# Expert output rows sent back to their tokens through device memory, and a second expert stage written out with six weight buffers

### Which function is being tuned?

```python
# layer 0, H = 512, FF = 2048
top_idx = jnp.argmax(gate_logits, axis=-1)
for e in range(8):
    mask = (top_idx == e)[..., None].astype(x.dtype)
    h = jax.nn.relu(jnp.einsum('bsd,df->bsf', x, w1[e]) + b1[e])
    y = jnp.einsum('bsf,fd->bsd', h, w2[e]) + b2[e]
    out = out + mask * y
...
# layer 1, H = 512, I = 256
rw = jax.nn.sigmoid(top_v)
for e in range(8):
    mask = (sel == e).astype(x.dtype)
    xs = x * (rw * mask)[:, None]
    g = xs @ w_gate[e].T
    u = xs @ w_up[e].T
    out = out + u * jax.nn.silu(g) @ w_down[e].T
...
x = x + _L0_ffn_ref(_layernorm(x, axis=-1), ...)
...
x = x + _L1_ffn_ref(_layernorm(x, axis=-1), ...)
```

### What does the change do?

- `combine` is kept for the last tile of the first stage and the last two of the second. The output of the other tiles is copied from PSUM to SBUF (`rows_out`) and stored over the tile's rows in `tokens_at` (`store_rows`). GpSimd then gathers each token's row from there (`rows_to_tokens`, four indirect DMAs a stage) into `xn`, and VectorE adds it to X (`add_rows`). A token whose slot is in a tile that went through `combine` reads the block of zeros behind the tiles.
- X is no longer put into the PSUM banks by an identity product. VectorE adds the banks to X at the end of each stage, where ScalarE (or both engines) copied them before.
- The second expert stage is written out in place of a loop. It has six weight buffers for two, reads all ten tiles of rows at once into buffers of their own, and alternates PSUM banks and the buffers of the hidden units. TensorE does the down product of a tile after the gate and up products of the next.

```diff
-            def token_rows(l, t):
+            def store_rows(l, t):
+                wait_in_loop(y_written[l], t + 2)
+                dst = tokens_at[l].rearrange("(t p) d -> t p d", p=P)
...
+                sp.dma_start(dst, y_out).then_inc(y_stored[l], 16)
...
             for n in range(2):
-                sp.wait_ge(down_done, n + 1)
+                small_loads(n, n)
+            tiles3.wait_ready(sp, ("o4", B - 1))
+            for n in range(2, NF):
                 small_loads(n, n)
...
+            all_rows(1, 2, 16)
+            all_rows(2, 5, 64)
+            all_rows(5, TILES, 160)
+            for t in range(BACK[1]):
                 sp.wait_ge(down_done, t + 1)
...
+                store_rows(1, t)
+            for b in range(B):
+                sp.wait_ge(x_added, B + b + 1)
                 sp.dma_start(out[b], X[:, b]).then_inc(stored, 16)
...
+            def rows_to_tokens(l):
+                pool.wait_ge(scattered[l], 16 * B)
+                pool.wait_ge(back_known[l], 1)
+                pool.wait_ge(y_stored[l], 16 + BACK[l] * 16)
+                for b in range(B):
+                    pool.indirect_dma_start(xn[:, b], None, tokens_at[l],
+                                            bass.IndirectOffsetOnAxis(ap=back_int[:, b:b + 1], axis=0))\
+                        .then_inc(rows_back[l], 16)
...
+            def rows_out(l, t):
+                dve.wait_ge(y_stored[l], t * 16 + 16)
+                dve.tensor_copy(y_out, ps[:, 2]).then_inc(y_written[l], 1)
...
+            def add_rows(l):
+                dve.wait_ge(rows_back[l], 16 * B)
+                for b in range(B):
+                    ins = dve.tensor_tensor(X[:, b], X[:, b], xn[:, b], ALU.add)
+                last_step(ins)
...
-            with dve.Fori(0, TILES) as t:
-                split_quarter(t, 0)
-                split_quarter(t, 1)
-                next_put(0, t)
-                split_quarter(t, 2)
-                split_quarter(t, 3)
+            with dve.Fori(0, BACK[0]) as t:
+                for q in range(4):
+                    split_quarter(t, q)
                 dve.wait_ge(quarter_done, t * 4 + 8)
-                tile_output(0, t)
+                rows_out(0, t)
+            for q in range(4):
+                split_quarter(BACK[0], q)
+            add_rows(0)
+            dve.wait_ge(quarter_done, BACK[0] * 4 + 8)
+            tile_output(0, 0)
+            dve.wait_ge(combined[0], 1)
+            dve.wait_ge(dve_step, steps[0])
+            for b in range(B):
+                dve.tensor_tensor(X[:, b], ps[:, 4 + b], X[:, b], ALU.add).then_inc(x_added, 1)
...
+            for t in range(TILES + 1):
+                if t < TILES:
+                    gated_units(t)
+                if t >= 1:
+                    dve.wait_ge(down_done, t)
+                    if t - 1 < BACK[1]:
+                        rows_out(1, t - 1)
+                    else:
+                        tile_output(1, t - 1 - BACK[1])
+            add_rows(1)
+            dve.wait_ge(combined[1], TILES - BACK[1])
...
             for b in range(B):
-                pe.matmul(ps[:, 4 + b], ident[:], X[:, b], start=True, stop=False)
-                pe.matmul(ps[:, 4 + b], onehotT[:, b * P:(b + 1) * P], b2, start=False, stop=True)
+                pe.matmul(ps[:, 4 + b], onehotT[:, b * P:(b + 1) * P], b2, start=True, stop=True)
...
-                    if q == 0:
-                        combine(0, t)
                     project(t, q)
-            combine(0, TILES)
+            combine(0, 0, False)
...
-            for b in range(B):
-                pe.matmul(ps[:, 4 + b], ident[:], X[:, b], start=True, stop=True)
...
+            for t in range(TILES):
+                gate_up(t)
+                if t + 1 < TILES:
+                    turn_tokens(1, t + 1)
+                if t >= 1:
+                    down(t - 1)
+            combine(1, 0, True)
+            down(TILES - 1)
+            combine(1, 1, False)
```

More of the change, by code:

```diff
@@ L229, in build @@
         pick = part(39, B, P)
-        put = overlay("put", 40 * 2 * KB, [P, T], F32R)
+        BACK = (TILES - 1, TILES - 2)
+        puts = [overlay(f"put{n}", at * 2 * KB, [P, T], F32R) for n, at in enumerate((40, 36))]
+        y_out = part(35, D)
         y_hi = overlay("y_hi", 41 * 2 * KB, [P, D], F32R)
@@ L237, in build @@
         zeros = overlay("zeros", 84 * KB, [P, D])
+        back_row = overlay("back_row", 182 * KB + 256, [P, 3, B])
+        back_int = overlay("back_int", 182 * KB + 384, [P, B], mybir.dt.int32)
         slot_int = overlay("slot_int", 182 * KB + 128, [P, B], mybir.dt.int32)
@@ L251, in build @@
         ident_r = overlay("ident_r", 179 * KB + 512, [P, P], F32R)
[L253 to L257, removed]
+        NF = 6
+        wg = [part(at, KD, I1) for at in (17, 48, 0, 6, 56, 62)]
+        wu = [part(at, KD, I1) for at in (19, 50, 2, 8, 58, 64)]
+        wd = [part(at, IB, D) for at in (21, 52, 4, 10, 60, 66)]
+        ROWS_AT = (27, 28, 29, 30, 31, 32, 33, 34, 44, 45)
+        rows_of = [None] + [part(at, D) for at in ROWS_AT]
+        sgF = [part(at, IB, P)[:] for at in (25, 26)]
+        huF = [part(at, IB, P)[:] for at in (12, 13)]
         ps = ctx.enter_context(nc.psum_tensor("ps", [P, 8, 512], F32))
@@ L274, in build @@
         var_ready = [sem(f"var_ready{n}") for n in range(6)]
-        std_ready = [sem(f"std_ready{n}") for n in range(6)]
+        std_ready = sem("std_ready")
         xn_ready = [sem(f"xn_ready{n}") for n in range(6)]
@@ L286, in build @@
         masks_made = sem("masks_made")
-        pool_step = sem("pool_step")
         q_ready = sem("q_ready")
@@ L338, in build @@
         put_ready = [sem("put_ready0"), sem("put_ready1")]
-        tile_step = [sem("tile_step0"), sem("tile_step1")]
         gathered = [sem("gathered0"), sem("gathered1")]
@@ L351, in build @@
         combined = [sem("combined0"), sem("combined1")]
-        x_copied = sem("x_copied")
-        out_copied = [sem("out_copied_act"), sem("out_copied_dve")]
+        y_stored = [sem("y_stored0"), sem("y_stored1")]
+        back_known = [sem("back_known0"), sem("back_known1")]
+        rows_back = [sem("rows_back0"), sem("rows_back1")]
+        x_added = sem("x_added")
         mask_rounded = sem("mask_rounded")
@@ L362, in build @@
         row0_written = sem("row0_written")
-        wF_loaded = [sem("wF_loaded0"), sem("wF_loaded1")]
+        wF_loaded = [sem(f"wF_loaded{n}") for n in range(NF)]
         choice_ready = sem("choice_ready")
@@ L548, in _, with token_rows @@
                 sp.dma_start(dst, a[src]).then_inc(wD_loaded, 16)
-            def token_rows(l, t):
-                wait_in_loop(gathered[l], t)
-                src = tokens_at[l].rearrange("(t p) d -> t p d", p=P)
+            def token_rows(t):
+                wait_in_loop(gathered[0], t)
+                src = tokens_at[0].rearrange("(t p) d -> t p d", p=P)
                 src = src[t] if isinstance(t, int) else src[bass.ds(t, 1)].rearrange("o p d -> (o p) d")
-                sp.dma_start(rows_in, src).then_inc(rows_in_loaded[l], 16)
+                sp.dma_start(rows_in, src).then_inc(rows_in_loaded[0], 16)
+            def store_rows(l, t):
+                wait_in_loop(y_written[l], t + 2)
+                dst = tokens_at[l].rearrange("(t p) d -> t p d", p=P)
+                dst = dst[t] if isinstance(t, int) else dst[bass.ds(t, 1)].rearrange("o p d -> (o p) d")
+                sp.dma_start(dst, y_out).then_inc(y_stored[l], 16)
             def tile_loads(t, e):
-                token_rows(0, t)
+                token_rows(t)
                 for q in range(4):
@@ L562, in tile_loads @@
                     quarter_loads(e, q)
+                store_rows(0, t - 1)
             sp.wait_ge(scattered[0], 16 * B)
@@ L570, in _ @@
                 tile_loads(t, sp.value_load(expert_int[0:1, bass.ds(t - E, 1)], min_val=0, max_val=E - 1))
-            token_rows(0, TILES)
+            token_rows(TILES)
             sp.wait_ge(quarter_done, 4 * TILES + 4)
@@ L590, in _, with all_rows @@
             tiles3.wait_read(sp, "slot_row")
[L591 to L599, removed]
-                sp.wait_ge(down_done, t + 1)
-                small_loads(t % 2, sp.value_load(expert_int[0:1, t - E:t - E + 1], min_val=0, max_val=E - 1))
-            token_rows(1, TILES)
+            def all_rows(lo, hi, so_far):
+                for t in range(lo, hi):
+                    sp.dma_start(rows_of[t], tokens_at[1].rearrange("(t p) d -> t p d", p=P)[t])\
+                      .then_inc(rows_in_loaded[1], 16)
+                sp.wait_ge(rows_in_loaded[1], so_far)
+            all_rows(1, 2, 16)
+            all_rows(2, 5, 64)
+            all_rows(5, TILES, 160)
+            for t in range(BACK[1]):
+                sp.wait_ge(down_done, t + 1)
+                e = t + NF
+                if e == E:
+                    sp.wait_ge(experts_known[1], 1)
+                if e < TILES:
```

(147 more changed lines are left out.)

### Where does the old version spend its time?

How to read it: one execution, slowest core, us unless ns; L and a number is a source line. 1 busy time by engine, 2 the same in 40 slices (tenths; PEclk the granted TensorE clock), 3 DMA queues, 4 the chain that set the end, 5 groups by cost and what they waited for, 6 DMA issues and landing times.

```text
span 1558.5 us, 26045 instructions
## 1 busy us (share of the span) xinstructions
PE 1456.5 (93%) x10532; PEld 1126.8 (72%) x10532; DVE 785.3 (50%) x1244; ACT 591.2 (38%) x1098; POOL 208.4 (13%) x360
## 2 busy tenths in 40 slices
PE   7999999999999999988988889999999798877898
PEld 4888888887788888754476569999999545444686
DVE  6255654565455544445775235555556326355333
ACT  4244544454344543452333024444444225143011
POOL 4312321232122311000030010000000003022100
PEclk9999999999999999999988789999999899999799
DMA  5161311130113110160005218878788300200264
GB/s 231 32 213 55 109 28 28 39 125 22 28 28 109 28 26 24 31 254 16 0 1 214 110 46 320 334 293 328 301 318 318 135 0 1 81 1 1 88 236 168
DMA packets 43130, 184.00 MB, mean 118 GB/s; under 512 B 7576, under 2 KB 7704, under 8 KB 27680
## 3 DMA queue, kind: packets, MB, share of 16 engines
q1 hardware_dynamic: 42400, 180.62, 32.0%
q0 software_dynamic: 640, 2.10, 0.4%
HBM read 156.47 MB, written 9.44 MB: 106 GB/s over the span
## 4 chain that ended last, share of the span: by engine, by line
PE 87%; DVE 7%; ACT 2%; POOL 2%; issue 1%; DMA 1%; SPq 0%; DVEq 0%; ACTq 0%
PE ps L1553 11%; PE ps L1555 10%; PE ps L1791 10%; PE ps L1554 10%; PE ps L1528 8%; PE ps L1596 7%; PE ps L1520 7%; PE ps L1587 5%; PE ps L1607 4%; PE ps L1782 3%; PE ps L1932 3%; POOL arena L712 2%; PE ps L1512 1%; PE ps L1939 1%; DVE sums L1418 1%
## 5 line engine op out<-in xcount | busy, mean ns | idle before, releaser
L1072 DVE TENSOR_REDUCE negmax<-ps 128x1 f32<-128x1024 f32 x128 | 151.2, 1220 | 90.5 <-PE ps L1587 90.4
L1791 PEld LDWEIGHTS ps<-arena,w1q 128*128 128x128 f32 x1408 | 162.2, 192 | 3.3 <-issue 0.8
L1791 PE MATMUL ps<-arena,w1q 128*128 128x128 f32 x1408 | 162.6, 275 | 0.0
L1596 PEld LDWEIGHTS ps<-ident,probs 128*128 128x128 f32 x1024 | 115.3, 141 | 59.1 <-issue 50.9
L1553 PE MATMUL ps<-w_hi,ctx_hi 128*128 128x256 f32 x512 | 150.3, 294 | 0.8 <-ACT K_tile L757 0.8
L1554 PE MATMUL ps<-w_lo,ctx_hi 128*128 128x256 f32 x512 | 144.8, 283 | 0.0
L1555 PE MATMUL ps<-w_hi,ctx_lo 128*128 128x256 f32 x512 | 144.5, 282 | 0.0
L769 ACT ACTIVATE probs<-ps,negmax 128x1024 f32<-128x1024 f32 x128 | 141.6, 1120 | 1.5 <-PE ps L1596 1.5
L1596 PE MATMUL ps<-ident,probs 128*128 128x128 f32 x1024 | 138.3, 278 | 2.1 <-DVE probsT L1080 1.2
L1366 DVE TENSOR_TENSOR w_lo<-arena,w_hi 128x2048 fp32r<-128x2048 f32 x44 | 100.8, 2290 | 75.1 <-ACT w_hi L877 75.1
L1080 DVE COPY probsT<-ps 128x512 f32<-128x512 f32 x128 | 87.8, 686 | 84.7 <-PE ps L1596 84.7
(11 more groups left out here) (255 smaller groups left out, 2507.6 us busy)
## 6 DMA issues: line engine op xcount, KB each, us to landing
w1q<-in_w SPq DMA_DIRECT2D x44, 1026.0 KB, 5.7
arena<-in_w SPq DMA_DIRECT2D x44, 1024.0 KB, 7.8
ctx_raw<-in_ctxT SPq DMA_DIRECT2D x16, 1024.0 KB, 5.1
K_rows<-K_tile SPq DMA_DIRECT2D x256, 64.0 KB, 2.0
tokens_at<-zeros SPq DMA_DIRECT2D x24, 256.0 KB, 3.1
arena<-tokens_at SPq DMA_DIRECT2D x22, 256.0 KB, 3.9
arena<-in_wg SPq DMA_DIRECT2D x11, 512.0 KB, 4.0
arena<-in_wu SPq DMA_DIRECT2D x11, 512.0 KB, 4.9
```

The lines of the kernel that those rows point to most:

```text
L1072: ins = dve.tensor_reduce(negmax[:, i % 2, 1 + c:2 + c], ps[:, 2 * c:2 * c + 2], AX.XY, ALU.max)
L1596: ins = pe.transpose(ps[:, 4 + q % 2, (c % 4) * P:(c % 4 + 1) * P], probs[:, c * P:(c + 1) * P], ident[:])
L1791: ins = pe.matmul(ps[:, q % 2, m * P:(m + 1) * P], w1q[q][:, k * FQ + m * P:k * FQ + (m + 1) * P], xg[:, k], start=(k == 0), stop=(k == KD ...
```

### What were the times without the change?

| | |
|---|---|
| Median of 3 runs | 1563.43 us (1558.77 to 1564.45) |
| Profiled execution, its own time | 1560.22 us |
| Its span | 1558.5 us |
| PE busy | 1456.5 us (93%) |
| DVE, ACT, POOL busy | 785.3, 591.2, 208.4 us |
| DMA moved | 184.00 MB, mean 118 GB/s |
| Chain that ended last, by engine | PE 87%, DVE 7%, ACT 2%, POOL 2% |

### What was predicted before the run?

The prediction took TensorE to bound both expert stages: 38.9 us of combines and 6.9 of identity products, less 6 for open ends, give about 40 us saved. It forecast 1523 us, range 1513 to 1537.

### Faster or slower?

Run time went down by 2.3%.

The changed kernel took 1525.92 us (median of 4 runs, 1523.25 to 1529.36), the kernel before 1563.94 us on the same chips: a ratio of 0.9766 with a 95% interval of 0.9745 to 0.9788, or 2.3% faster (36.6 us by the ratio, 38.0 between the medians). The profiled execution has a span of 1520.0 us, 38.5 less than that of before.

The account below looks back on a forecast made before the run.

Parts of the forecast that it names:

- Every removed combine is removed time (38.9 us for 21): Both expert stages: TensorE bounds them, so 11 and 10 combines removed at 1.85 us each save 38.9 us.
- Identity product of X (6.9 us): Both expert stages: TensorE no longer does this product, saving 2 x 3.44 = 6.9 us.
- The open ends (6 us): Ends of both expert stages: work no longer covered by TensorE costs 6 us against the gains.
- VectorE's adds and statistics after the first stage: After the first stage: VectorE adds X and takes statistics where ScalarE had shared the work, costing about 2 us.
- The split that now stands open ahead of the second-last combine: Second stage: the split of the tile before the last now stands ahead of its combine, costing 1.4 us.
- The end of the kernel: End of second stage: adds of banks and rows cost about 2.5 us more than four copies on two engines.
- GpSimd's read of the rows back from device memory: Second stage's end: copy, store, four indirect issues and landing (2.7), near 11 us, mostly hidden behind about 14 of TensorE work.
- the sum: Whole kernel: gains of 45.8 us less 6 us of open ends, about 40 us saved.
- The rival, a first stage bound by DMA, with stores that hold up the output copies (1567 us): First stage: stores queued behind weight loads cost 4 us a tile, about 1567 us; chance of a slower kernel 0.03.

### Why was the prediction right, and what it did not see?

**Outcome.** The prediction was 1523 us with a range of 1513 to 1537; the kernel took 1525.92 us, 2.3% less than before (ratio 0.9766, 0.9745 to 0.9788). The main cause is the one it named: 21 of 24 combines (the products by which TensorE sent a tile's output back to its tokens), 1.84 us each, are no longer done on the engine that sets the end of both expert stages. But it took them as earned by removal alone, and that step missed something: in the second stage the gain hangs on the six weight buffers as well.

**Every removed combine is removed time (38.9 us for 21).** True in the first stage. With only the combines left out of the old kernel, the time from its first product to its last fell from 297.1 to 277.2 us, 19.9 us for 11 combines of 1.83. In the second stage it is true only with more buffers. The same kernel kept two of them, and its stretch from the first gate product to the last split fell from 83.75 to 75.9 us, 7.9 us for ten combines worth 18.4. (The split is VectorE's work on an output ahead of its combine.) TensorE waited five times for weights, 6.2 us, and the chain ran from the down product over the issue of the next load to its landing 5.7 us later. With six buffers and the loop over the tiles written out, still without those combines, the stretch was 68.3 us, another 7.6, and no wait for weights was left. From the down product that frees a buffer to the gate product that needs its load were 7.0 us. Before the change, the tile's 7.58 us were just long enough to cover that; 6.06 us, or the 5.73 us of the changed kernel, are not. The Trainium skill, "Perfetto Trace Analysis", section Optimization Strategy, says that the same gap repeating on the engine that should be saturated can mean that the buffers for the next tile are too few. The five waits of up to 1.6 us in this trace agree.

**What the rest of the new form is worth.** Alone, nothing: the changed kernel with the combines of all eleven tiles back in its second stage had tiles of 7.58 us, a stretch of 84.2 us for 83.75 before, and took 1540.5 us. Together with the removal it is needed. With three buffers the changed kernel took 1539.0 us, with two 1609.2 us, far slower than the kernel before: in the new order the next user of a buffer follows at once on the down product that frees it, so two buffers leave no time for a load. The new order itself pays 0.33 us a tile, since in the old one TensorE waits some 0.3 us a tile for VectorE's last step on the hidden units once no combine lies between (tiles of 6.06 us for 5.73).

**Identity product of X (6.9 us).** It was said to give 3.44 us in each stage, and it did in the second. In the first it alternated with the product of the output bias: both together took 8.2 us before, the latter alone takes 3.6 us now, 4.6 us less. This term was 1.2 us too small.

**The open ends (6 us).** VectorE's adds and statistics after the first stage: 2 us said, 1.76 measured. The split that now stands open ahead of the second-last combine: 1.4 said, 1.5 measured. The end of the kernel: 2.5 said, 0.35 measured (8.75 to 9.10 us), since the adds of gathered rows ran on VectorE while TensorE did its last combine. GpSimd's read of the rows back from device memory was hidden in the second stage, as forecast: the rows landed 3.5 us (median) after each issue, not 2.7 as said, but VectorE began to add them only when its last split was done, so nothing waited for them.

**What the sum lacked.** In the second stage TensorE waits for ScalarE's copy of the tokens before its first two tiles (1.6 us), which the identity product and combine had covered, and for the output copy behind a late store (0.9 us). With the open split these make up most of what the second stage's stretch lacks: it gave 14.9 us where its ten combines are worth 18.4.

Two groups of products ran slower, 3.2 us in all. The gather product of the second stage (TensorE's work ahead of its first gate product) took 6.73 us for 5.18, at a granted clock of 0.55 for 0.72, and the first 64 products of the first stage took 8.97 us for 7.34, at 0.81 for 1.00. Whether the change brings this is open. In all seven kernels profiled beside the one before, that gather took 5.5 to 6.8 us. Two of them had the old form of both stages but for combines and weight buffers, with 6.6 to 6.7 us, so the new form of the second stage is not needed for it. But all seven lack the first stage's combines, and the kernel before has one profile. The slow first products stand in four of five profiles with the new form of the first stage and in none of three with the old. In the fifth, the changed kernel with three weight buffers, whose first stage is the same, they took 7.34 us at 1.00.

On the other side, the first stage began 1.6 us earlier for reasons outside the sum: its gather took 5.27 us for 6.08, and the work ahead of it 0.8 us less. So gains of 2.8 us (identity product 1.2, the earlier start 1.6) and a cost put 2.2 us too high at the end stand against 2.5 us of waits and 3.2 of slower products, none of which the sum had. They nearly cancel: that it came out within 3 us is partly luck.

**The rival, a first stage bound by DMA, with stores that hold up the output copies (1567 us).** It did not happen: the stage gave 18.3 us from its first product to its last split. It was further off than the DMA share of 0.92 in the changed kernel makes it look. With six more stores of the output a tile, 1.57 MB, the first stage moved 407 GB/s at a share of 1.0 and a tile still took 25.74 us; the kernel took 1530.8 us, some 5 to 7 more. Its trace shows a wait of 4.6 us in place of 1.5 behind the stage, where the late stores delayed the gather of rows. The Trainium skill, "DMA: Bandwidth & Descriptors", section Bandwidth, gives 435 GB/s as the ceiling of the 16 ports, and about 358 for each core when both cores of an HBM domain stream. Only one core ran here, and the 407 GB/s of that trace lie between the two: they agree with the first bound.

### What carries over to other kernels?

When work is taken from the bounding engine, the tile gets shorter and every round trip that one tile had just covered comes to light: before summing, compare the new tile time with each load's way from the freed buffer to its landing (here 5.73 us, or 6.06 in the old order, against 7.0 us), and with each chain on the other engines that the removed work had hidden. Buffers and a new order can be worth nothing before a removal and be needed after it, so test the parts on the side where they can show. A DMA share of 0.92 was no bound here, and what late stores delayed was found behind the stage, not in it.

### What did the hardware show that was not expected?

- Busy share of the DMA engines is no linear gauge of room: 349 GB/s came with 0.92, 407 GB/s with 1.00, and the second still did not slow TensorE.
- A wait on TensorE can cost twice. With two weight buffers, each of nine waits of 7.4 us was followed by 32 matmuls in 5.3 to 6.6 us for 3.57, some 2 us more each time, at a mean granted clock of 0.76 (TensorE falling from its 2.4 to its 1.2 GHz level for part of the time). With three, the same 32 matmuls took 5.46 and 5.47 us at a granted clock of 0.69 behind waits of 2.3 and 3.9 us, but 3.84 us behind waits of 1.4, 1.3 and 0.2 us (the clock behind the first of these was 1.00).
- A stage's first matmuls can run slow in one profiled execution and at full clock in another of the same code: 64 products took 8.97 us in the profile of the changed kernel and 7.34 us with three weight buffers in the second stage, and from its first product to its last the first stage was 1.7 us shorter there.
